# A new place for every step in the list that all engines follow, and no identity matmuls between them

## What was changed

Every step gets a fixed place in the list: for each kind of step, `PLACES` holds the places of its steps, and `in_places` hands them out in the order in which the steps of that kind came before, so that steps of one kind keep their order among themselves unless their places say otherwise. The slots are still computed, but only the order within a kind is left of them. The 14 entries of `FILL` at steps of the list go, 89 of the 93 matmuls; the entry of 4 matmuls behind the list stays. The wait ahead of the score rows becomes narrower: a pair of heads waits for the high part of the keys and for its own low part, where both pairs waited for the low part of the second pair. The wait for all low parts moves to the first block of the sweep.

```diff
-STEPS = transformer_steps()
+PLACES = {
...
+    "rows": (420, 425, 440, 442, 452, 457, 473, 476, 489, 499, 510, 512, 538, 539, 546, 555, 676, 682, 688, 694, 703, 709,
...
+    "max": (427, 429, 443, 448, 468, 471, 484, 495, 497, 505, 513, 532, 540, 543, 554, 559, 680, 685, 691, 697, 705, 712, 730,
...
+    "shift": (433, 475, 480, 508, 515, 536, 550, 565, 687, 702, 717, 747, 808, 826, 852, 872, 912, 927, 938, 962, 971, 994,
...
+    "block": (454, 459, 478, 490, 492, 516, 520, 524, 541, 557, 561, 569, 692, 696, 704, 706, 727, 731, 742, 744, 755, 757,
...
+    "wo": (590, 964, 1050, 1484, 1568, 1924),
...
+}
+
+
+def in_places(steps):
+
+    left = {part: list(places) for part, places in PLACES.items()}
+    placed = sorted((left[part].pop(0), part, key) for part, key in steps)
+    assert [place for place, _, _ in placed] == list(range(len(steps))) and not any(left.values())
+    return [(part, key) for _, part, key in placed]
+
+
+STEPS = in_places(transformer_steps())
...
 FILL = {
-    ("project", 3, 3, 1, 0): 9, ("project", 3, 1, 2, 1): 7, ("values", 77): 7, ("maxima", 4, 0): 7,
-    ("rows", 41, 0): 2, ("context_rows", 4, 3): 10, ("ln_features", 4, 1): 3, ("context_rows", 0, 1): 1,
-    ("project", 3, 0, 2, 2): 4, ("values", 3): 1, ("project", 3, 2, 1, 3): 4, ("turn2", 0, 0): 28, ("rows", 25, 0): 2,
-    ("up3", 1): 4, ("turn_probs3",): 4,
+    ("turn_probs3",): 4,
 }
...
+def last_low(l, g, h):
+
+    if l == LAST:
+        return max([number("low", l, g, 1, KEYS)] + [number("low", l, g, OWN_HALF, j) for j in (PAIR0, PAIR1)])
+    return max(number("low", l, g, h, j) for j in (KEYS, PAIR0, PAIR1))
...
@@ rows @@
                 n = sweep_keys(i)
-                if l == LAST:
-                    pe.wait_ge(low_ready, number("low", l, g, 1, KEYS))
-                    pe.wait_ge(low_ready, number("low", l, g, OWN_HALF, PAIR1))
-                else:
-                    pe.wait_ge(low_ready, number("low", l, g, qt // TPH, PAIR1))
+                pe.wait_ge(high_ready, number("high", l, g, 1 if l == LAST else qt // TPH, KEYS))
+                pe.wait_ge(low_ready, number("low", l, g, OWN_HALF if l == LAST else qt // TPH, (PAIR0, PAIR1)[pair]))
...
@@ score_block @@
+                if b == FIRST_BLOCK[i]:
+                    pe.wait_ge(low_ready, last_low(l, g, qt // TPH))
                 pe.matmul(to, k_high[:, g, tok(kb)], q, start=True, stop=False)
```

More of the change, by code:

```diff
@@ L407, in transformer_steps @@
     return [(part, key) for _, part, key in sorted(steps, key=lambda s: s[0])]
-STEPS = transformer_steps()
+PLACES = {
+    "masks": (1, 24),
+    "context_high": (0, 147),
+    "ln_stats": (2, 7, 73, 107, 114, 156, 239, 286, 299, 349, 368, 460),
+    "ln_rsqrt": (3, 10, 77, 109, 119, 157, 242, 289, 302, 352, 369, 463),
+    "keys_high": (5, 205),
+    "ln_norm": (4, 12, 85, 110, 123, 159, 247, 292, 303, 354, 371, 509),
+    "x_high": (8, 19, 91, 117, 130, 163, 306, 357),
+    "ln_features": (6, 16, 88, 115, 128, 162, 304, 356),
+    "context_low": (13, 230),
+    "x_low": (9, 21, 93, 120, 131, 169, 307, 358),
+    "constants": (51,),
+    "keys_low": (15, 232),
+    "context_rows": (11, 22, 31, 39, 316, 321, 367, 372),
+    "spread": (18, 25, 27, 195, 224, 226),
+    "context_max": (17, 26, 35, 43, 318, 323, 370, 377),
+    "maxima_out": (32, 55, 326, 382),
+    "place": (23, 29, 33, 198, 227, 233),
+    "maxima": (30, 53, 325, 381),
+    "context_scores": (34, 36, 42, 44, 47, 60, 62, 71, 74, 79, 328, 329, 332, 333, 343, 386, 392, 395, 405, 410),
+    "absolute_sums": (14,),
+    "context_probs": (37, 40, 45, 48, 50, 64, 69, 75, 80, 82, 330, 331, 334, 338, 346, 390, 396, 404, 411, 414),
+    "context_values": (49, 52, 54, 57, 59, 67, 81, 83, 84, 87, 337, 340, 347, 350, 353, 399, 421, 428, 430, 437),
+    "mean": (28,),
+    "mean_scale": (38,),
+    "context_normal": (61, 90, 355, 441),
+    "context_features": (68, 97, 361, 447),
+    "context_turn": (65, 94, 359, 444),
+    "query_weights_high": (78,),
+    "absolute_max3": (46,),
+    "stage_out": (70, 99, 108, 151, 228, 281, 296, 345, 363, 446),
+    "values_of2": (89, 104),
+    "add": (72, 103, 112, 153, 236, 285, 297, 348, 366, 451),
+    "ternary": (41, 58),
+    "values_of2_out": (105, 121),
+    "turn_max3": (56,),
+    "query_weights_low": (98,),
+    "matrix_max3": (63,),
+    "spread_max3": (66,),
+    "ternary_up": (96, 102, 122, 124),
+    "scales3": (76,),
+    "relu": (100, 106, 125, 127),
[39 rows of a table added]
+    "aw_high": (287, 341, 339, 327, 639, 636, 767, 886, 1176, 1192, 1308, 1350, 1736, 1720, 1866, 1802),
+    "aw_low": (351, 374, 360, 336, 655, 716, 800, 889, 1245, 1241, 1322, 1420, 1767, 1833, 1868, 1821),
+    "square": (373, 529, 601, 693, 977, 1055, 1117, 1215, 1503, 1573, 1633, 1735, 1928, 1985, 2149),
+    "rsqrt": (375, 533, 602, 695, 982, 1058, 1119, 1217, 1506, 1576, 1636, 1740, 1930, 1986, 2150),
+    "scale": (376, 548, 603, 708, 987, 1064, 1123, 1220, 1517, 1577, 1640, 1779, 1931, 1987, 2151),
+    "tokens": (379, 562, 606, 714, 998, 1070, 1128, 1243, 1524, 1584, 1647, 1795, 1933, 1990, 2153),
+    "features": (378, 558, 604, 711, 995, 1067, 1125, 1238, 1521, 1581, 1643, 1793, 1932, 1989, 2152),
+    "tokens_low": (380, 567, 608, 725, 1026, 1094, 1132, 1254, 1541, 1610, 1649, 1805, 1935, 1992, 2158),
+    "project": (383, 384, 389, 401, 458, 402, 418, 413, 434, 435, 450, 472, 477, 486, 571, 580, 585, 598, 605, 618, 623, 664,
[5 rows of a table added]
+    "rotate": (385, 387, 393, 406, 412, 422, 436, 438, 466, 481, 488, 491, 574, 582, 589, 610, 631, 637, 667, 700, 718, 741,
[4 rows of a table added]
+    "rope": (388, 391, 397, 409, 417, 426, 439, 445, 470, 487, 493, 500, 578, 588, 593, 615, 634, 642, 721, 728, 738, 752,
[4 rows of a table added]
+    "high": (398, 400, 407, 416, 423, 431, 449, 465, 485, 494, 506, 511, 587, 594, 597, 641, 652, 661, 729, 739, 745, 762,
[4 rows of a table added]
+    "ones_beside_values": (394,),
+    "low": (403, 408, 415, 424, 432, 453, 462, 474, 517, 522, 526, 553, 595, 596, 660, 668, 669, 677, 734, 746, 751, 769, 787,
[4 rows of a table added]
+    "values_out": (464, 419, 600, 726, 865, 1009, 1164, 1247, 1370, 1451, 1703, 1770, 1837, 1973, 2024, 2012),
+    "rows": (420, 425, 440, 442, 452, 457, 473, 476, 489, 499, 510, 512, 538, 539, 546, 555, 676, 682, 688, 694, 703, 709,
[5 rows of a table added]
+    "max": (427, 429, 443, 448, 468, 471, 484, 495, 497, 505, 513, 532, 540, 543, 554, 559, 680, 685, 691, 697, 705, 712, 730,
[5 rows of a table added]
+    "shift": (433, 475, 480, 508, 515, 536, 550, 565, 687, 702, 717, 747, 808, 826, 852, 872, 912, 927, 938, 962, 971, 994,
+        1006, 1027, 1198, 1222, 1252, 1268, 1314, 1345, 1375, 1390, 1433, 1439, 1448, 1486, 1493, 1512, 1530, 1546, 1715,
+        1743, 1771, 1800, 1819, 1846, 1864, 1896, 2043, 2071, 2098, 2125),
+    "block": (454, 459, 478, 490, 492, 516, 520, 524, 541, 557, 561, 569, 692, 696, 704, 706, 727, 731, 742, 744, 755, 757,
[6 rows of a table added]
+    "probs": (456, 461, 483, 501, 503, 518, 527, 530, 544, 560, 566, 572, 699, 701, 707, 710, 732, 735, 750, 753, 758, 764,
[6 rows of a table added]
+    "select_x": (455,),
+    "values": (467, 469, 496, 504, 507, 528, 531, 534, 551, 564, 573, 576, 713, 715, 719, 720, 748, 749, 774, 776, 780, 796,
[6 rows of a table added]
+    "normalise": (479, 502, 519, 535, 537, 563, 577, 579, 722, 782, 810, 811, 845, 887, 913, 930, 968, 970, 1004, 1008, 1028,
+        1030, 1043, 1044, 1256, 1302, 1312, 1352, 1394, 1398, 1430, 1457, 1474, 1480, 1519, 1522, 1544, 1547, 1561, 1562,
+        1751, 1809, 1830, 1870, 1875, 1895, 1914, 1917, 2074, 2102, 2127, 2144),
+    "turn": (482, 514, 523, 542, 545, 568, 581, 584, 737, 792, 816, 853, 855, 893, 945, 947, 978, 984, 1012, 1018, 1031, 1035,
+        1045, 1047, 1262, 1311, 1323, 1357, 1408, 1410, 1458, 1465, 1494, 1502, 1528, 1536, 1551, 1553, 1563, 1565, 1765,
+        1812, 1841, 1876, 1885, 1900, 1918, 1920, 2085, 2115, 2129, 2145),
+    "out": (498, 521, 525, 547, 556, 570, 583, 586, 770, 798, 821, 857, 869, 896, 950, 952, 981, 986, 1015, 1022, 1033, 1037,
+        1046, 1049, 1290, 1320, 1326, 1372, 1412, 1425, 1461, 1468, 1499, 1513, 1534, 1538, 1555, 1558, 1564, 1567, 1768,
+        1825, 1849, 1880, 1887, 1905, 1919, 1922, 2091, 2117, 2131, 2146),
+    "w_high": (549, 552, 575, 607, 611, 613, 626, 647, 1077, 1078, 1095, 1097, 1108, 1114, 1122, 1147, 1597, 1601, 1611, 1614,
+        1635, 1638, 1641, 1665),
+    "wo": (590, 964, 1050, 1484, 1568, 1924),
+    "add_attn": (599, 974, 1054, 1498, 1572, 1927),
+    "w_low": (591, 592, 619, 629, 630, 633, 646, 650, 1084, 1099, 1101, 1106, 1124, 1127, 1129, 1170, 1606, 1612, 1617, 1618,
+        1642, 1646, 1648, 1670),
+    "route": (609, 1010, 1073, 1532, 1590, 1934, 2154),
+    "top": (614, 1013, 1076, 1535, 1594, 1936, 2155),
[3 rows of a table added]
+    "silu": (621, 624, 638, 644, 651, 659, 671, 678, 1051, 1057, 1061, 1068, 1074, 1087, 1093, 1100, 1107, 1118, 1131, 1136,
```

(22 more changed lines are left out.)

## The computation

```python
x = x + L0_xattn(layernorm(x), ctx, ctx, ...)      # 16 heads
x = x + L0_ffn(layernorm(x), ...)                  # ternary weights
x = x + L1_xattn(layernorm(x), ctx, ctx, ...)
x = x + L1_ffn(layernorm(x), ...)                  # weights and inputs rounded to 4 bits
x = x + L2_xattn(layernorm(x), ctx, ctx, ...)
x = x + L2_ffn(layernorm(x), ...)                  # the transformer below
x = x + L3_xattn(layernorm(x), ctx, ctx, mask)
x = x + L3_ffn(layernorm(x), ...)                  # 8 experts of width 512

# L2_ffn
for l in range(4):
    h = rms(x, ln1_w[l])
    q, k, v = (h @ wq[l], h @ wk[l], h @ wv[l])    # q: 16 heads of 64; k, v: 4 heads of 64
    q, k = rope(q), rope(k)
    attn = softmax(q @ k.T / 8 + causal_bias)
    x = clip(x + (attn @ v) @ wo[l], -100, 100)
    h = rms(x, ln2_w[l])
    comb = top-2 of softmax(h @ wr[l]), normalised
    x = clip(x + sum_e comb[e] * ((silu(h @ wg[l, e]) * (h @ wu[l, e])) @ wd[l, e]), -100, 100)
```

## Where the time went without the edit

| | |
|---|---|
| time, median of 3 runs | 804.74 us (804.64 to 808.91) |
| span of the profiled execution, slowest core | 802.8 us (the eight cores: 788.8 to 802.8) |
| TensorE matmul busy | 671.3 us, 84% of the span, 5857 matmuls |
| VectorE busy | 515.9 us, 64% |
| ScalarE busy | 342.2 us, 43% |
| GpSimd busy | 271.4 us, 34% |
| identity matmuls (L1055) | 93, 25.0 us busy |

### Profiler output for the unedited kernel

The page is one execution under the profiler, slowest core; times in us unless marked ns, Lnnn a source line. Parts: engine busy times, 40 slices in busy tenths (PEclk is TensorE's granted clock), DMA queues, the critical chain, the costliest instruction groups (busy, mean ns, idle before and its releaser), DMA issues.

```text
span 802.8 us, 15962 instructions; the slowest of 8 cores (788.8 to 802.8 us)
## 1 busy us (share of the span) xinstructions
PE 671.3 (84%) x5857; PEld 556.9 (69%) x5857; DVE 515.9 (64%) x1432; ACT 342.2 (43%) x741; POOL 271.4 (34%) x387
## 2 busy tenths in 40 slices
PE   4978798367878889788999878999978889699878
PEld 3867575136756777667898667789957669456768
DVE  4443665775785696867588886766977635662442
ACT  2312264121545355655445665543546432352321
POOL 6223541211563144655204554620255220431000
PEclk9986998569969899999999999999999988688768
DMA  7200000002060000000050000003200004500320
GB/s 216 74 1 1 0 2 1 0 0 86 1 183 3 1 24 14 13 2 22 8 156 23 15 13 1 3 28 107 63 13 25 1 28 124 192 1 2 86 72 4
DMA packets 13285, 32.29 MB, mean 40 GB/s; under 512 B 2917, under 2 KB 6143, under 8 KB 13082
## 3 DMA queue, kind: packets, MB, share of 16 engines
q1 hardware_dynamic: 13210, 31.28, 13.2%
HBM read 31.21 MB, written 0.07 MB: 39 GB/s over the span
## 4 chain that ended last, share of the span: by engine, by line
PE 61%; DVE 16%; issue 11%; POOL 6%; ACT 5%; DMA 0%; SPq 0%; POOLq 0%; DVEq 0%; ACTq 0%
PE psum L1417 6%; PE psum L1484 5%; PE psum L1076 4%; PE psum L1078 4%; PE psum L1077 4%; PE psum L1510 4%; PE psum L1357 3%; PE psum L1055 3%; PE psum L1444 3%; DVE negmax L2284 3%; DVE q_parts L2272 3%; PE psum L1385 2%; PE psum L1392 2%; PE psum L1153 2%; POOL rot_cos L1014 2%
## 5 line engine op out<-in xcount | busy, mean ns | idle before, releaser
L1761 ACT ACTIVATE probs_block<-psum 128x512 f32<-128x512 f32 x136 | 80.4, 598 | 97.1 <-PE psum L1392 95.5
L1026 POOL TENSOR_TENSOR q_shift<-ident,negmax 64x256 fp32r<-64x256 f32 x104 | 66.4, 638 | 108.4 <-issue 61.9
L2284 DVE TENSOR_REDUCE negmax<-psum 128x2 f32<-128x1024 f32 (+3 forms) x104 | 87.6, 848 | 20.5 <-PE psum L1367 10.2
L1417 PEld LDWEIGHTS psum<-v_ones,probs_block 128*64 128x64 f32 x2176 | 72.9, 143 | 28.5 <-issue 22.6
L1013 POOL TENSOR_TENSOR rot_sin<-rot_sin,rope 128x256 f32<-128x256 f32 x80 | 60.5, 757 | 84.2 <-DVE rot_sin L2257 83.2
L1417 PE MATMUL psum<-v_ones,probs_block 128*64 128x65 f32 x2176 | 83.7, 231 | 0.0
L1357 PE MATMUL psum<-k_high,q_parts 128*128 128x512 f32 (+3 forms) x208 | 58.6, 365 | 21.8 <-DVE negmax L2284 15.9
L2272 DVE TENSOR_TENSOR q_parts<-rot_cos,q_parts 64x256 fp32r<-64x256 f32 (+1 forms) x112 | 60.0, 535 | 19.1 <-ACT q_parts L1753 17.3
L1385 PE MATMUL psum<-q_parts,k_high 128*128 128x512 f32 x136 | 63.9, 470 | 4.2 <-DVE y L2328 2.6
L1014 POOL TENSOR_TENSOR rot_cos<-rot_cos,rot_sin 128x256 f32<-128x256 f32 (+1 forms) x88 | 64.6, 735 | 6.9
L1392 PE MATMUL psum<-q_shift,k_low 128*128 128x512 f32 x136 | 60.6, 446 | 1.1 <-POOL q_shift L1026 1.1
(11 more groups left out here) (385 smaller groups left out, 1638.3 us busy)
## 6 DMA issues: line engine op xcount, KB each, us to landing
stream<-in_expert_w SPq DMA_DIRECT2D x32, 384.0 KB, 3.5
stream<-in_expert_w SPq DMA_DIRECT2D x8, 768.0 KB, 6.9
aw<-in_attn_w SPq DMA_DIRECT2D x16, 224.0 KB, 2.6
wo_sb<-in_wo SPq DMA_DIRECT2D x4, 512.0 KB, 3.5
rope<-in_rope SPq DMA_DIRECT2D x1, 1024.0 KB, 5.1
nv_space<-in_nvw SPq DMA_DIRECT2D x1, 768.0 KB, 10.5
work<-in_l1wq SPq DMA_DIRECT2D x1, 512.0 KB
work<-in_l1wk SPq DMA_DIRECT2D x1, 512.0 KB
```

Of the source, the lines that this page charges most:

```text
L1417: mm = pe.matmul(bank[5 + i % 2][mine, h * VC:(h + 1) * VC], probs_block[:, b % PBUFS, tok(h)][:, mine], v_ones[:, g, kb, :], start=first ...
L1761: nc.scalar.activation(probs_block[:, b % PBUFS, :], bank[2 + b % SBUFS], ACT.Exp).then_inc(block_exp, 1)
L2284: nc.vector.tensor_reduce(negmax[:, i % 3, 2 * pair:2 * pair + 2], scores, AX.X, ALU.max, negate=True).then_inc(max_done, 1)
```

## Timing with the edit

The edit saved 9.0% of the run time.

| | before | after |
|---|---|---|
| time, median of 5 runs | 804.74 us (804.33 to 809.28) | 735.45 us (732.27 to 750.13) |
| ratio after to before | | 0.9098, 95% interval 0.9056 to 0.914 |
| span of the profiled execution, slowest core | 802.8 us | 733.5 us |
| core 4 of the profiled execution | 788.8 us | 729.3 us |
| TensorE matmul busy, idle (slowest core) | 671.3, 131.5 us | 625.5, 108.0 us |

A forecast was written before the change was run, and what follows sets the result against it. TensorE was taken to bound the kernel where the change acts, its matmuls 61% of the chain that ended last. 804.7 - 10 (identity matmuls) - 14 (order and wait) + 4 (clock) = 785 us, range 755 to 815 us.

The forecast's parts named there:

- identity matmuls taken away: Removing 89 of 93 identity matmuls on TensorE, 24 us of the chain, returns 10 us; waits take the place of the rest.
- TensorE's three largest waits for VectorE: Waits for row maxima, normalised tokens and normalised attention output, 15.9 + 12.9 + 12.1 = 40.9 us; a third returned.
- a lower clock: Stretches that now start at the lower clock level, without identity matmuls ahead of them, cost 4 us.
- the term for order and wait: New order and split wait shorten TensorE's three largest movable waits for VectorE, 40.9 us, by a third: 14 us.
- a slower end: Clock near 0.54 behind every former identity matmul place; two or three stretches losing 7.8 us, nothing from order: near 822 us.

## Looking back

### Why the forecast had the direction right and little more than a quarter of the gain

The prediction was 785 us, 755 to 815; measured were 735.45 us. It said that identity matmuls taken away bring 10 us, that order and a narrower wait shorten TensorE's three largest waits for VectorE by a third, 14 us, and that a lower clock takes 4 us back. The time fell, as forecast, and the term for order and wait did carry the gain; its size and the reckoning behind it were wrong.

**The main cause.** The new order of the steps made the kernel faster, and the narrower wait in front of the score rows let it; the identity matmuls did not. Without identity matmuls, and with both pairs of heads waiting for both low parts (a low part is what rounding left of a query or key), the new order took 760.05 us where the old order took 804.72 on the same chip: 45 us. With the narrow wait, in which a pair waits for its own low part alone, the new order took 735.45 us, on another chip: some 25 us less again. With the identity matmuls in both kernels, order and wait together took the time from 798.54 to 734.37 us on one chip, 64 us. Of the 59.5 us that one core, core 4, gained, 41.3 are in the three long stretches of the transformer's layers and 5.6 in its first attention; the new order ahead of the transformer alone, with the transformer in the old order, took 788.17 us.

What the new list does is to put more places between a step and the step that reads its result. Measured in places of the list, in the layers before the last: from a projection to its low part 22.6 before and 47.9 after; from the normalised attention output to its transposition 3.6 and 9.9; from the first score rows of a sweep (one key group with one tile of queries) to its first block of 128 keys 29.6 and 38.6. Engines that take their steps in the order of the list then find more results finished when they come to them. Two links were tried by themselves. With 60 projections and their rotations put back towards the old distance, the kernel took 0.9395 of the time before instead of 0.9098, 24 us more; VectorE's wait for the projection was back at 20.2 us (20.1 before, 6.7 after), and 16.7 of the 41.3 us were gone. With the transposition alone put back it took 0.9176, 6 us more, of which 3 to 5 are in the long stretches and some of the rest is a lower granted clock. For these two links distance is shown to be a cause; for the rest of the list it is argued from them.

**The step that failed: the term for order and wait, 14 us, which measured 64.** It was worked out from three waits that the trace names for TensorE, with a third of each taken. Their sum did fall by 15.5 us, but that it did is luck: the wait for the attention output fell by 10.1 us, that for the row maxima by 5.5, that for the normalised tokens not at all. The time fell by more than four times as much. What the term left out is the rest of the chain: VectorE's waits for the projection, the high part and the output projection fell from 51.7 to 18.7 us, and in the long stretches TensorE was also busy for 21 us less (307.7 and 286.5 us), at most some 9 of them by a higher clock (an estimate from the granted clocks) and 3.4 as identity matmuls. VectorE was busy for 84% of these stretches afterwards, where it had been for 74%, TensorE for 93%, where it had been for 88%. That, with two engines so full, a wait saved on one also saves the other's next wait is argued from these numbers; no run shows it by itself.

**The wait was taken for part of the order, and more than a third of the gain hangs on it.** The prediction gave it no term of its own. With the order after but both pairs waiting for both low parts, the kernel took 760.05 us, some 25 us more than with the narrow wait. In the old order the narrow wait was worth nothing: the three long stretches took 352.2 us with it and 349.0 without. My own expectation for the wide wait, 733 to 748 us, missed as well.

**The identity matmuls: wrong in sign for the old order, not settled for the new.** 10 us were counted as returned. Taken away from the old order alone, they made the kernel 0.92% slower (interval 0.62 to 1.22%), 804.72 beside 798.54 us. They stood where TensorE waited, and held the clock: without them the granted clock was 0.65 instead of 0.75 over the 62 to 68 us ahead of the transformer. In the new order they cost 8.8 us up to the second half of the L1 attention (132.2 beside 123.4 us) and gave 4 to 5 us back in the last stretch. Over the whole kernel taking them away is worth between nothing, by the times on two chips (734.37 us with them, 735.45 without), and 9 us, by the ratios to the kernel before on each chip (0.9209 and 0.9098).

**The clock: a loss of the forecast size at the end, a gain in the layers.** 4 us were to be lost. Ahead of the transformer the granted clock fell indeed, 0.75 to 0.66 in one stretch of 62.4 us, which took as long as before. In the last stretch it fell from 0.89 to 0.83, and with the identity matmuls put back there it was 0.91 and the stretch 4 to 5 us shorter. In the layers the sign was the other way: the denser order held the clock up without help, 0.97, 1.00 and 1.00 in the long stretches where 0.93, 0.97 and 1.00 had been granted. The forecast of a slower end, a clock near 0.54 behind every place of an identity matmul, came true only in small, in the old order; two or three of its stretches of 7.8 us add up to 820 to 828 us, where it said 822.

**About 10 of the 69 us are the late end of the slowest core.** On the slowest core of the kernel before, TensorE was granted 0.77 between 706.5 and 757 us where core 4 got 0.93, and it ended 14 us behind core 4; after, the slowest core is 4.2 us behind. Whether the order changed that was not tried.

**What stays open.** In the long stretches the two links put back account for 16.7 and for 3 to 5 of the 41.3 us, and the narrow wait for 22.6, each measured alone, so that they may overlap; the score rows, blocks and experts were not put back by themselves. In four sweeps of the new list the low part of the keys, too, stands behind the score rows, by 7 to 28 places; that the rows no longer wait for it was not put back either. The list also sets the turns in which steps use the shared PSUM banks, and what that is worth was not separated. Of the 12.3 us at the start it is known that they need both, order and absence of identity matmuls: the old order without them takes 136.7 us there, the new order with them 132.2, the new order without 123.4, the old one with them 135.7. Which of the steps moved there counts was not tried.

### What to carry to other kernels

Where engines follow one common list, count for each producer the places up to its reader, and read the waits of every engine along that chain, not only those of the busiest: when 60 projections were put back close to their readers, VectorE's wait for them came back from 6.7 to 20.2 us, and the kernel took 24 us more. The Trainium skill, Perfetto Trace Analysis, section Optimization Strategy, says that where the most-contended engine changes over time, interleaving those regimes may help; here experts, projections and attention were interleaved already, and another order of the same steps, with the narrower wait, still took 41 us from the layers (348.1 to 306.8 us). Before a step is pulled ahead of others, see which waits were written for the old order: a wait for more than a step reads cost nothing there and some 25 us here. Matmuls that only hold the clock should be tried again with each new order, since what they cost and give changes with it.

### What the runs showed of the hardware

In the kernel before, cores 0 and 1 of die 0 were granted 0.77 between 706.5 and 757 us, while in that same stretch cores 2 to 7 got between 0.91 and 0.93: in this execution two cores of one die ran at a lower clock than the other two of it, and they set the time of the kernel. Core 1 between 700 and 740 us:

```profile
700.00:740.00 40.00, 38.70 (x347) 24.91 (x347) 19.44 (x48) 19.13 (x47) 12.06 (x23) 0.81 0.00 1
```

The clock was 0.81 in each 10 us of this stretch, so a value between 0.5 and 1 is not always a mix of these two. In the kernel after, all eight cores were granted 0.81 for 33 to 37 us in their last stretch; in the four kernels that ran on the chip where the kernel before took 798.54 us, the records of no core show it.
